# Attention and expert loops written out, with a deeper gather-ahead and a later scatter in the expert stage

## The chip, the cores and the metric

One core of one Trainium2 chip. The metric is the device time of one execution in microseconds (us). "Before" is the kernel as it stands, "after" is the changed one.

## The reference, cut to what matters

Two adaLN blocks on x of shape (2, 1024, 256), all in float32. Each block is `x = x + ga * attention(h)` and then `x = x + gb * ffn(h)`, with h a modulated layer norm.

```python
# block 0: 4 key groups x 4 query heads of 128, causal softmax over 1024 positions; dense ffn
# block 1: 16 heads from low-rank projections, causal; then a mixture of experts on all 2048 tokens:
logits = xf @ gate_w.T
scores = softmax(logits)
gate_vals, idx = top_k(scores, 6)                 # 64 experts, at most 128 rows for each
buf = full((64, 128), N); buf = buf.at[fe, pos].set(ft, mode='drop')
xe = xpad[buf]                                    # the rows of an expert (gather)
h = silu(einsum('ecd,eid->eci', xe, w1)) * einsum('ecd,eid->eci', xe, w3)
ye = einsum('eci,edi->ecd', h, w2)
routed = (ye[fe, pc] * keep * gate_vals).reshape(N, 6, 256).sum(axis=1)
z = silu(xf @ sw1.T) * (xf @ sw3.T) @ sw2.T       # shared expert
return routed + z
```

## The kernel before

All semaphores are written by hand; each engine (PE, ACT, DVE, POOL, SP) has its own program.

**Attention** (`attention(L)` on PE, ACT, DVE and POOL, for block L = 0 and 1). There are G * B = 8 groups of work n = g * 2 + b, for key group g and batch b. One group is a fixed list of steps (scores, exponentials, turning the probabilities, products with the values, projections of the next group in between), the same list for every group; only the last group leaves the projections ahead out. Each of the four engines runs g = 0, 1, 2 in a loop (`Fori(0, G - 1)`, two groups in the body: PE L555, ACT L770, DVE L989, POOL L1288) and g = 3 written out behind it. So there are two branches back in each block: from group 1 to group 2 and from group 3 to group 4. From group 5 to group 6 the loop is left, and from 6 to 7 the code is straight. The step that ends a tile of 128 rows is DVE's add into X at L969; there are 8 in each group.

**Experts.** The stage comes last but for the final sums. The 64 experts go in order e = 0 to 63, 128 row slots for each:

- POOL gathers the expert's rows from `h_rows` in HBM into `xe` (`gather`, L1344, an indirect DMA of 128 rows of 1 KB).
- PE turns them (`turn_rows`, L670), ACT copies them to `xeT` (L841), PE makes the two up products (`up`, L680, 12 matmuls), ACT takes the tanh (L846, L847), DVE multiplies (L1172 to L1180), PE makes the down product (`down`, L687 and L688). PE's order is up(e), turn_rows(e + 1), down(e - 1).
- ACT scales the result by the gate into `ys` (`scaled`, L863).
- POOL adds `ys` to the sums in HBM (`scatter`, L1351, an indirect DMA that accumulates). There are two sums, `routed_sum_0` for even and `routed_sum_1` for odd experts.
- SP keeps a ring of 8 experts' weights: the load for e + 8 (L359, L360; 544 KB) waits for down(e).

What binds the order: `xe` and `ys` have 4 places each. POOL issues gathers 0 to 3, and then for each e: wait for turn_rows(e), gather(e + 4), scatter(e). scatter(e) waits for `ys` of e and for the landing of scatter(e - 2), the last one to the same sum:

```python
            def scatter(e):
                pool.wait_ge(s_ys, e + 3)
                if e >= 2:
                    pool.wait_ge(s_add[e % 2], 16 * (e // 2))
```

ACT's `scaled(e)` waits for the landing of scatter(e - 4), so that the place in `ys` is free. PE runs experts 8 to 55 in a loop of 6 iterations, ACT experts 8 to 59 in one of 13, DVE experts 2 to 63 in one of 31.

**End.** When all scatters to the even sum have landed SP loads that sum into `accs`, then the odd one into `zall`; DVE adds them to X in 16 operations (L1193 to L1200), and SP stores X.

Of the kernel before, what the change touches and what calls it, by code (L numbers as in the profile page):

```python
# [9 lines left out]
ACT = mybir.ActivationFunctionType  # L10
AX = mybir.AxisListType

P = 128
B, T, M = 2, 1024, 256
# [3 lines left out]
G, HG = 4, 4  # L18
# [3 lines left out]
E, I, TOPK, CAP = 64, 176, 6, 128  # L22
# [4 lines left out]
OUT_TILES = NT // OUT_PARTS  # L27
RING = 8
LN_EPS, RMS_EPS, HYP_EPS, MAX_NORM = 1e-5, 1e-6, 1e-7, 0.99
L1_SCALE = float((128 + DR) ** -0.5)  # L30
# [90 lines left out]
def settle(eng, passed):  # L121


    eng.sem_inc(passed, 1)


def program(nc, a, out):
    with ExitStack() as ctx:
# [153 lines left out]
        s_hst = [sem(f"h_rows_stored_{u}") for u in range(2)]  # L282
        s_xe = [sem(f"expert_rows_{u}") for u in range(4)]
        s_lg, s_sh, s_sact, s_dv, s_shf, s_z, s_zf = (
# [93 lines left out]
        def _(pe):  # L378
# [61 lines left out]
            def attention(L):  # L440
# [223 lines left out]

            def turn_rows(e, w, gathers):
                v = w % 2
                pe.wait_ge(s_xe[w % 4], gathers * 16)
                pe.wait_ge(s_xc, e + 1)
                for k in range(KT):
                    last = tr(ptp[v][:, k * P:(k + 1) * P], xe[:, w % 4, k * P:(k + 1) * P], ident[:])  # L670
                last.then_inc(s_xt, 1)
# [17 lines left out]

            def expert_group(r, first=False, last=False):  # L690
                for u in range(RING):
                    e = r * RING + u
                    up(e, u % 2, u, r)
                    if not (last and u == RING - 1):
                        turn_rows(e + 1, u + 1, r * (RING // 4) + (u + 1) // 4 + 1)
                    if not (first and u == 0):
                        down(e - 1, (u + 1) % 2, (u - 1) % RING)

            pe.wait_ge(s_zf, NT + 1)
            pe.wait_ge(s_shf, NT + 2)  # L700
            pe.wait_ge(s_slot, 1)
            turn_rows(0, 0, 1)
            expert_group(0, first=True)
            with pe.Fori(1, E // RING - 1) as r:
                expert_group(r)
            expert_group(E // RING - 1, last=True)
            down(E - 1, 1, RING - 1)


        @block.scalar  # L710
        def _(act):
# [23 lines left out]
            def attention(L):  # L735
# [32 lines left out]
                for h in range(HG):  # L768
                    exponent(0, 0, h, h)
                with act.Fori(0, G - 1) as g:  # L770
                    for b in range(B):
                        group(g, b, False)
                for b in range(B):
                    group(G - 1, b, b == B - 1)

# [67 lines left out]
            def expert(e, w, first=False, last=False):  # L843
                v = w % 2
                act.wait_ge(s_gu, e + 1)
                af(eg[0:I2, v, P:2 * P], sco[v][0:I2, P:2 * P], ACT.Tanh, scale=0.5)  # L846
                af(eg[:, v, 0:P], sco[v][:, 0:P], ACT.Tanh, scale=0.5).then_inc(s_eg, 1)  # L847
                if not last:
                    rows_copy(e + 1, 1 - v)
                if not first:  # L850
                    scaled(e - 1, (w - 1) % 4)
# [12 lines left out]

            rows_copy(0, 0)
            for e in range(8):
                expert(e, e % 4, first=(e == 0))
            with act.Fori(2, E // 4 - 1) as it:
                for w in range(4):
                    expert(it * 4 + w, w)  # L870
            for e in range(E - 4, E):
                expert(e, e % 4, last=(e == E - 1))
            scaled(E - 1, 3)


        @block.vector
        def _(v):
# [49 lines left out]
            def attention(L):  # L927
# [60 lines left out]

                with v.Fori(0, G - 1) as g:  # L989
                    for b in range(B):  # L990
                        group(g, b)
                for b in range(B):
                    group(G - 1, b, last=True)

# [174 lines left out]
            def expert(e, w):  # L1169
# [5 lines left out]
                v.wait_ge(s_ed, e + 1)  # L1175
                if not isinstance(e, int) or e >= 2:
                    v.wait_ge(s_y, e - 1)
# [26 lines left out]
        def _(pool):  # L1204
# [25 lines left out]
            def attention(L):  # L1230
# [55 lines left out]
                for c in range(AHEAD):  # L1286
                    roped(0, 1, HEADS[L][c], np_ + c)
                with pool.Fori(0, G - 1) as g:  # L1288
                    for b in range(B):
                        group(g, b, False)  # L1290
                for b in range(B):
                    group(G - 1, b, b == B - 1)

# [49 lines left out]
            def gather(e):  # L1343
                gp.indirect_dma_start(xe[:, e % 4, :], None, hd,  # L1344
                                      bass.IndirectOffsetOnAxis(toku[:, e:e + 1], 0)).then_inc(s_xe[e % 4], 16)

            def scatter(e):
                pool.wait_ge(s_ys, e + 3)
                if e >= 2:
                    pool.wait_ge(s_add[e % 2], 16 * (e // 2))  # L1350
                gp.indirect_dma_start(accd[e % 2], bass.IndirectOffsetOnAxis(toku[:, e:e + 1], 0), ys[:, e % 4, :], None,  # L1351
                                      compute_op=ALU.add).then_inc(s_add[e % 2], 16)
# [94 lines left out]
```

## Time and profile before

| | us |
|---|---|
| median of the 3 timed runs | 2274.8 (2273.8 to 2282.37) |
| the profiled execution, its own time | 2268.73 |
| its span | 2266.9 |
| PE busy / POOL busy | 2046.8 (90%) / 1017.3 (45%) |

The span has these stages, in us from its start: set-up and the first layer norm to 109; attention of block 0 from 109 to 1043; dense ffn, third layer norm and low-rank rows to 1149; attention of block 1 to 1881; router and shared expert to 2014; experts to 2239; final sums and store to 2267. Busy time counts neither waits nor the issue of a DMA from SP; POOL's indirect DMAs do show as instructions of POOL, whose length is the time in which POOL makes the descriptors. "idle before <-" tells how long an engine did nothing before an instruction and what ended that.

### The profile page before, as it was taken

The numbers are of one execution on the slowest core, as the hardware profiler recorded it, in microseconds if no ns is written. First come the engines' busy times: TensorE is split into PE (matmuls) and PEld (weight loads), VectorE is DVE, ScalarE is ACT, GpSimd is POOL, SyncE is SP. The second block draws the span as 40 slices with busy tenths as digits, with TensorE's granted clock in tenths as the row PEclk, the third lists the DMA queues.
The fourth block names the chain that finished last, engine by engine and source line by source line (L and its number), as shares of the span: only waits on it lengthen the run. The fifth ranks groups of instructions, "written<-read, shape, count | busy, mean of one in ns | idle before, by whom it ended". The sixth has DMA issues, their size and how long they took to land.

```text
span 2266.9 us, 31433 instructions
## 1 busy us (share of the span) xinstructions
PE 2046.8 (90%) x9802; PEld 1283.2 (57%) x9802; DVE 1107.1 (49%) x2519; ACT 908.1 (40%) x2179; POOL 1017.3 (45%) x855
## 2 busy tenths in 40 slices
PE   8799999999999999997679999999999997988884
PEld 5555555555555556565445555555555556876662
DVE  4633433333343334344665656556656564763335
ACT  2143434344334334345444544444444442223331
POOL 1244444454545363602165443454435502667773
PEclk9899999999999999999689999999999998999997
DMA  6000000000000000000000000000000005029996
GB/s 226 10 1 1 22 0 2 0 22 1 2 1 22 1 1 0 1 28 0 0 1 1 1 1 1 1 2 1 1 1 1 1 15 177 20 69 241 244 243 172
DMA packets 47418, 86.85 MB, mean 38 GB/s; under 512 B 7728, under 2 KB 34352, under 8 KB 46640
## 3 DMA queue, kind: packets, MB, share of 16 engines
q1 hardware_dynamic: 34992, 68.26, 8.8%
q0 software_dynamic: 12288, 16.79, 4.4%
q8 instruction: 82, 1.34, 0.3%
q14 instruction: 56, 0.46, 0.1%
HBM read 67.86 MB, written 17.17 MB: 38 GB/s over the span
## 4 chain that ended last, share of the span: by engine, by line
PE 51%; issue 19%; POOL 17%; DVE 6%; DMA 4%; ACT 2%; SPq 1%; POOLq 0%; DVEq 0%; ACTq 0%
PE sco L465 13%; PE ps L517 10%; PE ps L506 7%; PE ps L450 6%; PE ps L540 5%; POOL big L1247 3%; POOL rtv L1245 3%; POOL rtv L1243 3%; POOL rtv L1241 3%; DMA routed_sum<-big,toku 3%; POOL routed_sum L1351 2%; PE ps L426 2%; PE ps L521 1%; PE ps L529 1%; POOL big L1344 1%
## 5 line engine op out<-in xcount | busy, mean ns | idle before, releaser
L1241 POOL TENSOR_TENSOR rtv<-big,att 128x512 f32<-128x512 f32 (+1 forms) x134 | 170.9, 1275 | 693.6 <-ACT big L746 682.3
L506 PEld LDWEIGHTS ps<-ident,big 128*128 128x128 f32 x2304 | 273.3, 141 | 191.2 <-issue 142.4
L740 ACT ACTIVATE big<-rtv,nmax 128x128 f32<-128x128 f32 (+7 forms) x256 | 198.1, 774 | 383.8 <-DVE nmax L935 383.8
L506 PE MATMUL ps<-ident,big 128*128 128x128 f32 x2304 | 328.0, 275 | 15.4 <-ACT big L740 10.6
L960 DVE COPY PTs<-ps 128x512 f32<-128x512 f32 x216 | 147.7, 684 | 359.8 <-PE ps L506 359.3
L465 PE MATMUL sco<-hT,big 128*128 128x512 f32 (+3 forms) x768 | 297.3, 508 | 17.0 <-issue 16.5
L517 PE MATMUL ps<-PTs,att 128*128 128x512 f32 x576 | 294.8, 593 | 0.0
L740 ACT ACTIVATE big<-Ss,nmax 128x128 f32<-128x128 f32 (+7 forms) x256 | 197.9, 773 | 185.8 <-DVE nmax L935 184.8
L935 DVE CUSTOM_DVE_ANT_0 rtv<-sco,rtv 128x128 f32<-128x128 f32 (+7 forms) x256 | 192.8, 753 | 110.9 <-PE sco L465 109.6
L935 DVE CUSTOM_DVE_ANT_0 Ss<-sco,rtv 128x128 f32<-128x128 f32 (+7 forms) x256 | 191.3, 747 | 64.5 <-PE sco L465 49.8
L465 PEld LDWEIGHTS sco<-hT,big 128*128 128x128 f32 x768 | 130.5, 193 | 136.0 <-issue 113.9
L465 PE MATMUL sco<-big 128*128 128x512 f32 (+3 forms) x512 | 189.9, 484 | 16.9 <-issue 14.2
L540 PE MATMUL ps<-att,OTs 128*128 128x256 f32 x768 | 188.2, 381 | 11.9 <-DVE OTs L965 11.9
L965 DVE TENSOR_TENSOR OTs<-ps,Rs 128x512 f32<-128x512 f32 (+1 forms) x128 | 71.4, 558 | 222.4 <-PE ps L517 137.8
L1247 POOL TENSOR_TENSOR big<-rtv 128x512 f32<-128x512 f32 (+1 forms) x134 | 171.2, 1278 | 10.5
L1245 POOL TENSOR_TENSOR rtv<-big,att 64x512 f32<-64x512 f32 (+1 forms) x134 | 171.0, 1276 | 10.5
L1243 POOL TENSOR_TENSOR rtv<-big,att 64x512 f32<-64x512 f32 (+1 forms) x134 | 170.7, 1274 | 10.5
L746 ACT ACTIVATE big<-ps 128x512 f32<-128x512 f32 x134 | 80.0, 597 | 225.4 <-PE ps L450 184.7
L465 PEld LDWEIGHTS sco<-big 128*128 128x128 f32 x512 | 95.2, 195 | 114.3 <-issue 106.0
L758 ACT ACTIVATE PTs<-ps 128x512 f32<-128x512 f32 x216 | 127.5, 590 | 80.1 <-PE ps L506 80.0
L540 PEld LDWEIGHTS ps<-att,OTs 128*128 128x128 f32 x768 | 136.1, 191 | 34.8 <-issue 21.7
L450 PE MATMUL ps<-hT,att 128*128 128x512 f32 x308 | 146.0, 597 | 1.5 <-DVE att L1048 1.5
(200 smaller groups left out, 2942.1 us busy)
## 6 DMA issues: line engine op xcount, KB each, us to landing
att<-in_we SPq DMA_DIRECT2D x64, 496.0 KB, 3.9
routed_sum<-big SPq DMA_DIRECT2D x2, 2176.0 KB, 16.6
vbig<-routed_sum SPq DMA_DIRECT2D x8, 512.0 KB, 8.6
big<-in_wmod SPq DMA_DIRECT2D x2, 1536.0 KB, 8.5
att<-in_we SPq DMA_DIRECT2D x64, 48.0 KB, 4.2
att<-in_wq SPq DMA_DIRECT2D x4, 640.0 KB, 4.0
h_rows<-big SPq DMA_DIRECT2D x17, 128.0 KB, 1.7
X<-in_x SPq DMA_DIRECT2D x1, 2048.0 KB, 12.0
```

Of the source, the lines that this page charges most:

```text
L450: last = mm(o, WQ[:, k, m, :], hT[:, k, cols], start=(k == 0), stop=(k == KT - 1))
L465: last = mm(o[:, c0:c1], QT[:, j, i * P:(i + 1) * P], k_rhs, start=True, stop=True)
L506: last_ = tr(ptp[c % 2][:, h * P:(h + 1) * P], Pr[:, i % 2, h, j * P:(j + 1) * P], ident[:])
L517: last_ = mm(OTp[:, :], Vs[:, j, :], PT[0][c % 2], start=(j == 0), stop=(j == i))
L540: last_ = mm(mis[:, 0:M], OTs[:, h * P:(h + 1) * P], WO[:, h, :], start=(h == 0), stop=(h == nh - 1))
L740: af(Pr[:, i % 2, j, 0:(i + 1) * P], Ss[c % 2][:, 0:(i + 1) * P], ACT.Exp, scale=-1.0, bias=nmax[:, c % 2:c % 2 + 1], accum_out=rsum[:, i ...
L935: ve.tensor_tensor_reduce(Ss[c % 2][:, 0:w], sco[c % 2][:, 0:w], causal[:, T - w:T], -1.0, 3.0e38, ALU.add, ALU.min, nmax[:, c % 2:c % 2 + ...
L960: ve.tensor_copy(PT[L][c % len(PT[L])], ptp[1][:, :]).then_inc(s["ptV"], 1)
L1241: gp.tensor_tensor(r[lo:P, 0, :], q[lo:P], rope[lo:P, 0, w], ALU.mult).then_inc(s["ropem"], 1)
L1243: gp.tensor_tensor(r[lo:mid, 1, :], q[mid:P], rope[mid:P, 1, w], ALU.mult).then_inc(s["ropem"], 1)
L1245: gp.tensor_tensor(r[mid:P, 1, :], q[lo:mid], rope[lo:mid, 1, w], ALU.mult).then_inc(s["ropem"], 1)
L1247: gp.tensor_tensor(q[lo:P], r[lo:P, 0, :], r[lo:P, 1, :], ALU.add).then_inc(s["qk"], 1)
```

## The change

- The attention loops of PE, ACT, DVE and POOL are written out: all 8 groups of each block are straight code. The groups themselves do not change.
- The expert loops of PE, ACT and DVE are written out for all 64 experts. The settling increment in `scaled` goes away with the register arithmetic.
- `xe` gets 8 places (`ROWS`) in the first 256 columns of eight value tiles (`vbig`), and `ys` gets 8 places in `big`.
- POOL issues gathers 0 to 7 first. Then for each e: wait for turn_rows(e), gather(e + 8), and scatter(e - 2) (`LAG`). The last ten scatters follow one another.
- ACT's `scaled(e)` waits for the landing of scatter(e - 8) in place of scatter(e - 4).

What does not change: the wait of a scatter for the landing of the one two before it, SP's ring of 8 weights, the final sums.

```diff
+ROWS, LAG = 8, 2
...
-        xe = big[:, 7680:8704].rearrange("p (u n) -> p u n", u=4)
+        xe = vbig[:, 0:ROWS, 0:M]
...
-        ys = big[:, 10752:11776].rearrange("p (u n) -> p u n", u=4)
+        ys = big[:, 10752:12800].rearrange("p (u n) -> p u n", u=ROWS)
...
-                with pe.Fori(0, G - 1) as g:
+                for g in range(G):
                     for b in range(B):
-                        group(g, b, False)
-                for b in range(B):
-                    group(G - 1, b, b == B - 1)
+                        group(g, b, g == G - 1 and b == B - 1)
...
+            for e in range(E):
+                up(e, e % 2, e % RING, e // RING)
+                if e + 1 < E:
+                    turn_rows(e + 1)
+                if e:
+                    down(e - 1, (e - 1) % 2, (e - 1) % RING)
...
-            def scaled(e, w):
+            def scaled(e):
                 act.wait_ge(s_y, e + 1)
-                if isinstance(e, int):
-                    if e >= 4:
-                        act.wait_ge(s_add[w % 2], 16 * (e // 2 - 1))
-                    gate = slots[:, 1, e:e + 1]
-                else:
-                    act.wait_ge(s_add[w % 2], e * 8 - (16 + 8 * (w % 2)))
-                    gate = slots[:, 1, bass.ds(e, 1)]
-                settle(act, s_passed)
-                af(ys[:, w, :], (OTp, mis)[w % 2][:, 0:M], ACT.Copy, scale=gate).then_inc(s_ys, 1)
+                if e >= ROWS:
+                    act.wait_ge(s_add[e % 2], 16 * ((e - ROWS) // 2 + 1))
+                af(ys[:, e % ROWS, :], (OTp, mis)[e % 2][:, 0:M], ACT.Copy, scale=slots[:, 1, e:e + 1]).then_inc(s_ys, 1)
...
-            expert(0, 0)
-            expert(1, 1)
-            with v.Fori(1, E // 2) as it:
-                for w in range(2):
-                    expert(it * 2 + w, w)
+            for e in range(E):
+                expert(e, e % 2)
...
-            for e in range(4):
+            for e in range(ROWS):
                 gather(e)
-            for e in range(E):
-                if e + 4 < E:
+            for e in range(E + LAG):
+                if e + ROWS < E:
                     pool.wait_ge(s_xt, e + 1)
-                    gather(e + 4)
-                scatter(e)
+                    gather(e + ROWS)
+                if e >= LAG:
+                    scatter(e - LAG)
```

## Rows read from the trace of the kernel before

**Rows 1.** The page: the span, and the chain that ended last by engine.
```profile
span 2266.9 us, 31433 instructions
...
PE 51%; issue 19%; POOL 17%; DVE 6%; DMA 4%; ACT 2%; SPq 1%; POOLq 0%; DVEq 0%; ACTq 0%
```

**Rows 2.** Windows, block 0, one group each: length, busy by engine, PEclk, DMA.
```profile
123.36:240.33 116.97, 113.57 (x449) 67.69 (x448) 45.00 (x106) 46.55 (x102) 54.48 (x45) 1.00 0.00 1
240.33:360.12 119.79, 114.01 (x449) 67.62 (x448) 44.81 (x107) 46.57 (x102) 54.50 (x45) 1.00 0.03 11
...
477.10:597.81 120.71, 115.40 (x449) 68.82 (x448) 44.90 (x106) 46.68 (x102) 54.49 (x45) 0.99 0.03 11
...
714.79:831.69 116.90, 113.58 (x449) 67.70 (x448) 44.82 (x107) 46.54 (x102) 54.50 (x45) 1.00 0.03 11
```

**Rows 3.** The same windows for block 1.
```profile
1253.91:1346.94 93.03, 87.13 (x448) 50.20 (x448) 53.33 (x109) 43.97 (x98) 44.93 (x38) 1.00 0.00 1
...
1437.70:1533.23 95.53, 89.56 (x448) 51.96 (x448) 53.41 (x107) 44.09 (x98) 44.90 (x38) 0.96 0.00 1
...
1624.00:1714.83 90.83, 86.84 (x448) 50.26 (x448) 53.33 (x107) 43.96 (x98) 43.17 (x37) 1.00 0.00 1
```

**Rows 4.** Timeline of PE where one group follows another.
```profile
348.71 1.12 PE L465 MATMUL sco<-big 128*128 128x256 f32 x4 [1.89 <-issue]
...
466.43 1.03 PE L465 MATMUL sco<-rtv,big 128*128 128x256 f32 x4
...
1522.14 2.07 PE L465 MATMUL sco<-hT,big 128*128 128x256 f32 x4 [2.83 <-issue]
```

**Rows 5.** Windows of the expert stage, columns as in rows 2.
```profile
2057.00:2222.00 165.00, 147.49 (x887) 107.63 (x886) 55.88 (x196) 61.92 (x197) 126.60 (x99) 0.99 0.94 238
...
2057.00:2112.00 55.00, 50.54 (x306) 36.50 (x304) 18.87 (x66) 21.09 (x66) 43.21 (x34) 1.00 0.96 245
```

**Rows 6.** DMA queues from 2057 to 2222: packets, MB, share of 16 engines.
```profile
q1 hardware_dynamic: 9896, 26.40, 47.8%
q0 software_dynamic: 9413, 12.86, 45.8%
```

**Rows 7.** Timeline of POOL at the start of the expert stage.
```profile
2014.95 2.96 POOL L1344 DMA_INDIRECT big<-h_rows,toku  x1 [6.70 <-DVE toku L1159]
...
2024.96 0.95 POOL L1344 DMA_INDIRECT big<-h_rows,toku  x1 [0.30 <-issue]
2029.22 1.63 POOL L1351 DMA_INDIRECT routed_sum<-big,toku  x1 [3.32 <-ACT big L863]
```

**Rows 8.** Timeline of POOL in the middle: scatters 8, 11 and 24, gather 13.
```profile
2057.00 1.59 POOL L1351 DMA_INDIRECT routed_sum<-big,toku  x1 [1.42 <-DMA routed_sum<-big,toku]
2058.90 0.99 POOL L1344 DMA_INDIRECT big<-h_rows,toku  x1 [0.30 <-issue]
...
2067.21 1.59 POOL L1351 DMA_INDIRECT routed_sum<-big,toku  x1 [0.94 <-DMA routed_sum<-big,toku]
...
2109.75 1.59 POOL L1351 DMA_INDIRECT routed_sum<-big,toku  x1 [0.30 <-issue]
```

**Rows 9.** Timeline of POOL at the end of the stage: scatters 60 and 62.
```profile
2230.05 1.57 POOL L1351 DMA_INDIRECT routed_sum<-big,toku  x1 [0.30 <-issue]
...
2235.25 1.55 POOL L1351 DMA_INDIRECT routed_sum<-big,toku  x1 [0.93 <-DMA routed_sum<-big,toku]
```

**Rows 10.** The chain in order of time: landings of scatters 6, 9 and 62.
```profile
2049.51 6.71 DMA routed_sum<-big,toku
...
2060.20 6.24 DMA routed_sum<-big,toku
...
2235.25 3.72 DMA routed_sum<-big,toku
```

**Rows 11.** Timeline of PE: the up products of experts 32 and 33.
```profile
2129.72 1.58 PE L680 MATMUL sco<-big,att 128*112 128x128 f32 x12
2132.51 1.58 PE L680 MATMUL sco<-big,att 128*112 128x128 f32 x12
```

More of the change, by code:

```diff
@@ L282, in program @@
         s_hst = [sem(f"h_rows_stored_{u}") for u in range(2)]
-        s_xe = [sem(f"expert_rows_{u}") for u in range(4)]
+        s_xe = [sem(f"expert_rows_{u}") for u in range(ROWS)]
         s_lg, s_sh, s_sact, s_dv, s_shf, s_z, s_zf = (
@@ L663, in _, with turn_rows @@
             outs = (OTp, mis)
-            def turn_rows(e, w, gathers):
-                v = w % 2
-                pe.wait_ge(s_xe[w % 4], gathers * 16)
+            def turn_rows(e):
+                v = e % 2
+                pe.wait_ge(s_xe[e % ROWS], e // ROWS * 16 + 16)
                 pe.wait_ge(s_xc, e + 1)
                 for k in range(KT):
-                    last = tr(ptp[v][:, k * P:(k + 1) * P], xe[:, w % 4, k * P:(k + 1) * P], ident[:])
+                    last = tr(ptp[v][:, k * P:(k + 1) * P], xe[:, e % ROWS, k * P:(k + 1) * P], ident[:])
                 last.then_inc(s_xt, 1)
@@ L688, in down @@
                 mm(outs[v][:, 0:M], ehT[0:I2, v, P:2 * P], ring2[:, u, :], start=False, stop=True).then_inc(s_y, 1)
[L690 to L697, printed above, removed]
             pe.wait_ge(s_zf, NT + 1)
@@ L701, in _ @@
             pe.wait_ge(s_slot, 1)
[L702 to L706, printed above, removed]
+            turn_rows(0)
+            for e in range(E):
[4 more added lines that the diff above has]
+                    down(e - 1, (e - 1) % 2, (e - 1) % RING)
             down(E - 1, 1, RING - 1)
@@ L769, in attention @@
                     exponent(0, 0, h, h)
-                with act.Fori(0, G - 1) as g:
+                for g in range(G):
                     for b in range(B):
-                        group(g, b, False)
-                for b in range(B):
-                    group(G - 1, b, b == B - 1)
+                        group(g, b, g == G - 1 and b == B - 1)
             act.wait_ge(s_wm, 32)
@@ L850, in expert @@
                 if not first:
-                    scaled(e - 1, (w - 1) % 4)
-            def scaled(e, w):
+                    scaled(e - 1)
+            def scaled(e):
                 act.wait_ge(s_y, e + 1)
-                if isinstance(e, int):
-                    if e >= 4:
-                        act.wait_ge(s_add[w % 2], 16 * (e // 2 - 1))
-                    gate = slots[:, 1, e:e + 1]
-                else:
-                    act.wait_ge(s_add[w % 2], e * 8 - (16 + 8 * (w % 2)))
-                    gate = slots[:, 1, bass.ds(e, 1)]
-                settle(act, s_passed)
-                af(ys[:, w, :], (OTp, mis)[w % 2][:, 0:M], ACT.Copy, scale=gate).then_inc(s_ys, 1)
-            rows_copy(0, 0)
[L866 to L873, printed above, removed]
+                if e >= ROWS:
+                    act.wait_ge(s_add[e % 2], 16 * ((e - ROWS) // 2 + 1))
+                af(ys[:, e % ROWS, :], (OTp, mis)[e % 2][:, 0:M], ACT.Copy, scale=slots[:, 1, e:e + 1]).then_inc(s_ys, 1)
+            rows_copy(0, 0)
+            for e in range(E):
+                expert(e, e % 4, first=(e == 0), last=(e == E - 1))
+            scaled(E - 1)
         @block.vector
@@ L987, in attention @@
                     maximum(0, 0, h)
-                with v.Fori(0, G - 1) as g:
+                for g in range(G):
                     for b in range(B):
-                        group(g, b)
-                for b in range(B):
-                    group(G - 1, b, last=True)
+                        group(g, b, last=(g == G - 1))
             v.wait_ge(s_ac, 1)
@@ L1175, in expert @@
                 v.wait_ge(s_ed, e + 1)
-                if not isinstance(e, int) or e >= 2:
+                if e >= 2:
                     v.wait_ge(s_y, e - 1)
@@ L1181, in expert @@
                                         ALU.mult, ALU.mult).then_inc(s_eh, 1)
-            expert(0, 0)
-            expert(1, 1)
-            with v.Fori(1, E // 2) as it:
-                for w in range(2):
-                    expert(it * 2 + w, w)
+            for e in range(E):
+                expert(e, e % 2)
             for c in range(OUT_PARTS):
@@ L1287, in attention @@
                     roped(0, 1, HEADS[L][c], np_ + c)
-                with pool.Fori(0, G - 1) as g:
+                for g in range(G):
                     for b in range(B):
-                        group(g, b, False)
-                for b in range(B):
-                    group(G - 1, b, b == B - 1)
+                        group(g, b, g == G - 1 and b == B - 1)
             copies("A")
@@ L1343, in gather @@
             def gather(e):
-                gp.indirect_dma_start(xe[:, e % 4, :], None, hd,
-                                      bass.IndirectOffsetOnAxis(toku[:, e:e + 1], 0)).then_inc(s_xe[e % 4], 16)
+                gp.indirect_dma_start(xe[:, e % ROWS, :], None, hd,
+                                      bass.IndirectOffsetOnAxis(toku[:, e:e + 1], 0)).then_inc(s_xe[e % ROWS], 16)
             def scatter(e):
@@ L1350, in scatter @@
                     pool.wait_ge(s_add[e % 2], 16 * (e // 2))
-                gp.indirect_dma_start(accd[e % 2], bass.IndirectOffsetOnAxis(toku[:, e:e + 1], 0), ys[:, e % 4, :], None,
+                gp.indirect_dma_start(accd[e % 2], bass.IndirectOffsetOnAxis(toku[:, e:e + 1], 0), ys[:, e % ROWS, :], None,
                                       compute_op=ALU.add).then_inc(s_add[e % 2], 16)
-            for e in range(4):
+            for e in range(ROWS):
                 gather(e)
-            for e in range(E):
-                if e + 4 < E:
+            for e in range(E + LAG):
+                if e + ROWS < E:
                     pool.wait_ge(s_xt, e + 1)
-                    gather(e + 4)
-                scatter(e)
+                    gather(e + ROWS)
+                if e >= LAG:
+                    scatter(e - LAG)
 def _layouts(np, z):
```

## The prediction

> **What bounds the kernel now.** I read the page first. The chain that ended last is half PE, and then "issue" and POOL [rows 1]. So two things have to be looked at: what PE waits for in attention, where it is nearly always busy, and what POOL does in the last stage.
>
> In attention I cut the trace into windows from the first X add (L969) of one group to that of the next. Block 0 gives 116.97 us for a group inside the loop body, 119.79 and 120.71 where the loop branches back, and 116.90 where group 5 leaves the loop for the written-out group 6 [rows 2]. Block 1 gives 90.83 for a written-out group, 93.03 and 95.53 at the branches [rows 3]. PE has 448 matmuls in each. So a group costs the same in a loop and written out; only the branch costs. The timeline of PE shows where: after the last product of the old group PE stands idle for 1.89 us with nothing to wait for, while the same step without a branch (466.43) has no idle time; in block 1 one such gap is 2.83 us, the matmuls behind it take 2.07 us where four normally take about 1.1, and the granted clock of that window falls to 0.96 [rows 2 to 4].
>
> In the expert stage POOL sets the pace. One expert costs it a gather (0.99 us and 0.30 of issue before it) and a scatter (1.59 and 0.30), 3.18 us in all [rows 8]. PE in an unhindered stretch does one in 2.79 us [rows 11]. From scatter 8 to scatter 24 there are 52.75 us, 3.30 for each of 16 [rows 8]. The excess over 3.18 comes from scatters that wait for a landing: scatter 8 waited 1.42 us, scatter 11 0.94, instead of the usual 0.30 [rows 8]. Scatter 6 landed 6.71 us after its start, scatter 9 6.24 [rows 10]; scatter 11 starts 7.01 us after scatter 9, so 0.77 us pass from landing to start. Two scatters of one sum can then not be closer than landing + 0.77, and POOL's own work puts them 2 x 3.18 = 6.37 apart: a landing above 5.6 us stalls POOL. The DMA engines are nearly full too, 0.96 of the time in the first third and 0.94 over the stage [rows 5]. That makes 0.458 x 165 / 50 = 1.51 us for a gather and a scatter, and 0.478 x 165 / 47 (47 weight loads are issued in that window) = 1.68 us for an expert's weights [rows 6], 3.19 together. POOL and DMA have almost the same floor.
>
> **Part 1, attention written out.** It removes four branches on each of four engines. PE's is the one on the path: (119.79 - 116.97) + (120.71 - 116.90) + (93.03 - 90.83) + (95.53 - 90.83) = 2.82 + 3.81 + 2.20 + 4.70 = **13.5 us** [rows 2, 3]. What is late next: nothing that the straight transitions do not already have, since the one from group 5 to 6 runs at 116.90 and 90.83. Lower bound: only PE's idle time goes, two gaps of 1.89 and two of up to 2.83, 9.4 us [rows 4]; upper bound 13.5. I take 13.5, because the straight windows contain the slow matmuls as well.
>
> The Trainium skill (Runtime: NRT & Kernel Launch, Instruction fetch mechanics) says that instructions are prefetched strictly in sequence and that a taken branch to a page no longer held stops the engine until that page has been fetched. By that rule the four gaps go and no new ones come, which is also what the straight windows show.
>
> **Part 2, the expert loops written out on PE, ACT and DVE.** I cost this at nothing. A branch delays PE, ACT or DVE by some 2 us once in several experts, and POOL is behind all of them. From now on scatter(e - 2) needs a `ys` that is two experts old, which is the cover. If it were gone, PE at 2.79 us would still be below POOL's 3.18. A gain is not excluded either: a few scatters of before waited for `ys`, some 2 us in all. It is inside the pace below.
>
> **Part 3, order of POOL.** The count of gathers and scatters is the same; only their places move.
> - Start. Gathers 0 to 3 are the same instructions in the same place, the first of 2.96 us; gather 4 starts at 2024.96 [rows 7]. Behind it come gathers 5 to 10 (scatter 0 is issued after gather 10), seven with gather 4, at 0.99 + 0.30 each. Scatter 0 then starts at 2024.96 + 7 x 1.29 = 2034.0 instead of 2029.22. The 3.32 us in which POOL waited for the first `ys` are used.
> - Middle. Scatters 0 to 53 each have a gather ahead. At a pace p, scatter 53 starts at 2034.0 + 53p. The floor is p = 3.18. The wait for the landing of the scatter two before stays. Nothing else holds POOL: turn_rows(e) and `ys` are several experts ahead, since PE finds rows gathered eight ahead. PE therefore asks for weights sooner, and the DMA engines have fewer pauses. The work until scatter 53 is 54 x 1.51 + 56 x 1.68 = 175.6 us of all engines, beginning with the first reload at about 2029; at a share of 0.96 that is 182.9 us, and scatter 53, whose own landing is the end of it, starts at about 2208. The pace of the stretch of before with the same share, 3.30, gives 2034.0 + 174.9 = 2208.9. I take p = 3.30. Bounds: 3.18 (no stall) gives 2202.5; every landing as late as scatter 6, (6.71 + 0.77) / 2 = 3.74, gives 2232.2.
> - End. Ten scatters follow without gathers (before: four). Before, scatter 60 to 62 took 5.20 us, though POOL needs only 2 x 1.89 = 3.78, because the landing still takes 3.72 + 0.77 = 4.49 or more [rows 9, 10]. So 1.89 for scatter 54, then eight of (4.49 to 5.20) / 2, middle 2.42: scatter 62 starts 21.3 us after scatter 53 (19.9 to 22.7). Part of what is won at the start is lost here: six more scatters at 2.42 instead of 1.89 cost 3.2 us.
> - Sum: 2208.9 + 21.3 = 2230.2, against 2235.25 for scatter 62 before [rows 9]: **5.1 us** less. What follows (load of the sums, DVE, store) hangs on that landing and does not change.
>
> ACT's wait moves from the landing of scatter(e - 4) to that of scatter(e - 8). Behind it on ACT are the tanh of the next expert and the copy of the next rows, so it holds PE, but only once PE is some eight experts ahead of the scatters; that costs POOL nothing. The longer rows of `xe` in the value tiles change no instruction's size.
>
> **Sum.** 13.5 + 5.1 = 18.6 us off the profiled execution of 2268.7 us gives 2250.1. The timed runs of before have a median 6.1 us above that execution; carried over, **2256 us**.
>
> **Rivals.**
> - A, the expert stage gives nothing (p = 3.38). For it: 3.38 is about the mean of the whole stage of before (scatter 8 at 2057.00 to 62 at 2235.25, 3.30), with the worse stretches. Scatter 62 starts at 2034.0 + 179.1 + 21.3 = 2234.4, 0.9 us less. Sum 14.4: 2260.
> - B, POOL at its floor. For it: after scatter 53's weights are in, landings take 3.7 us as scatter 62's does. Against: DMA would have to be busy all the time. 2202.5 + 19.9 = 2222.4, 12.9 less. Sum 26.4: 2248.
> - C, the other side: landings under a full DMA. PE is no longer held back by gathers, so a weight load is always queued beside each scatter, and every landing takes what scatter 6's did. p = 3.74, scatter 62 at 2232.2 + 21.3 = 2253.5, 18.2 us later; with attention's 13.5 the kernel is 4.7 us slower, 2279.5. It turns from a gain to a loss at p = 3.65, a landing of 6.5 us on average. The halfway case, p = 3.50, gives 2034.0 + 185.5 + 21.3 = 2240.8, 5.6 later, sum -7.9: 2267. Against: POOL still cannot issue more, so the demand over the stage is the same, and 6.71 us is near the longest of before. The Trainium skill (DMA: Bandwidth & Descriptors, Queues, rings and completion order) says that each DMA engine goes round its queues packet by packet. By that rule a scatter's packets take turns with weight packets whenever both are queued, which is the mechanism of C and also caps it.
> - D, writing out attention does not do what it says: the gaps come from the start of each iteration and not from the branch. Then the sum is 5.1: 2269.5. Against: the windows from group 5 to 6 are the same transition without a branch.
>
> **How the numbers follow.** Forecast 0.42 (p from 3.22 to 3.34), A 0.20, B 0.17, C 0.14 (0.11 of it with p up to 3.6), D 0.05, others 0.02. A measurement of this kernel can tell about 0.5% (11 us) from no change. Forecast, A and B are beyond it. C is within it up to about p = 3.8 and short of it below 3.44, so its cases are mostly "same"; D is "same". Faster 0.80, same 0.16, slower 0.04. The range goes from B, less the 6 us by which timed and profiled runs differed, to the worse half of C and D: 2244 to 2270.
>
> **What would show it.** Right: windows over the two branch places of each block at 117 and 91 us and no PE gap after L540 there; scatter 0 at about 2034 less 13.5; 3.30 us from scatter to scatter; ten last scatters about 2.4 apart; PE's turn_rows not waiting for a gather. Wrong: gaps of 2 us still in attention (D); landings mostly above 6 us (C); scatters at 3.19 (B). If POOL's first gathers after the fourth take 2 us instead of 0.99, scatter 0 is 7 us later and the stage's gain is gone.

## The result, and the profile after

The changed kernel takes 2259.1 us (median of 5, 2254.7 to 2262.0) against 2274.8 before; the ratio is 0.9925, 95% interval 0.9901 to 0.9948. Its profiled execution takes 2254.7 us with a span of 2252.9, 14.0 less than that of before. The forecast was 2256, the range 2244 to 2270.

The page after, the lines of [rows 1]:

```profile
span 2252.9 us, 28320 instructions
...
PE 70%; DVE 8%; POOL 6%; DMA 6%; issue 5%; ACT 3%; SPq 1%; DVEq 0%; POOLq 0%; ACTq 0%
```

Attention, windows from the first X add of a group to that of the next (length, busy by engine, PEclk, DMA share, GB/s), for the places of [rows 2, 3] where the loops branched back, and one in front of a group that was written out before too:

```profile
242.51:359.41 116.90, 113.58 (x449) 67.61 (x448) 44.84 (x106) 46.60 (x102) 54.50 (x45) 1.00 0.03 11
476.30:593.21 116.91, 113.58 (x449) 67.61 (x448) 44.84 (x107) 46.61 (x102) 54.48 (x45) 1.00 0.03 11
710.11:827.00 116.89, 113.56 (x449) 67.60 (x448) 44.83 (x106) 46.59 (x102) 54.47 (x45) 1.00 0.03 11
...
1248.85:1339.36 90.51, 86.76 (x448) 50.24 (x448) 53.29 (x107) 43.99 (x98) 42.82 (x37) 1.00 0.00 1
...
1429.87:1520.37 90.50, 86.76 (x448) 50.23 (x448) 53.30 (x107) 43.99 (x98) 43.16 (x37) 1.00 0.00 1
```

The groups at the former branches are now like their neighbours, and the clock is at its full level (2.4 GHz) in each of these windows. The timeline of PE at the first of these places has no gap behind L541 (it was L540), where [rows 4] had 1.89 us:

```profile
347.02 1.97 PE L541 MATMUL ps<-att,OTs 128*128 128x256 f32 x8 [0.88 <-DVE OTs L944]
348.83 1.03 PE L466 MATMUL sco<-big 128*128 128x256 f32 x4
```

Idle time was only a part of what the branches cost before. PE's four gaps there (1.89, 1.91, 2.55 and 2.83 us) add up to 9.2 us; most of the rest is in matmuls that took longer. Directly after the second and the fourth gap the granted clock of before stood at its lower level (1.2 GHz) for 3.4 and 6.8 us. Windows of before over these two stretches, in which PEclk is 0.50:

```profile
585.70:589.10 3.40, 3.40 (x11) 2.77 (x11) 0.94 (x5) 1.47 (x4) 2.36 (x4) 0.50 0.03 7
...
1521.00:1527.80 6.80, 5.66 (x14) 3.88 (x15) 2.38 (x5) 2.19 (x6) 4.72 (x6) 0.50 0.01 4
```

The changed kernel has no such stretch in attention.

The expert stage is another matter. Timeline of POOL at its start, answering to [rows 7]: the first gather, the fifth, the eleventh, scatter 0 (L1316 is the gather, L1323 the scatter):

```profile
2002.08 2.96 POOL L1316 DMA_INDIRECT vbig<-h_rows,toku  x1 [6.70 <-DVE toku L1136]
...
2012.09 0.95 POOL L1316 DMA_INDIRECT vbig<-h_rows,toku  x1 [0.30 <-issue]
...
2019.59 0.95 POOL L1316 DMA_INDIRECT vbig<-h_rows,toku  x1 [0.30 <-PE ps L669]
2020.84 1.63 POOL L1323 DMA_INDIRECT routed_sum<-big,toku  x1 [0.30 <-issue]
```

POOL no longer waits there. Scatter 0 starts 18.76 us after the first gather. Then the pace: windows from scatter 0 to 26 and from 26 to 53, and the DMA queues of the first, answering to [rows 5, 6]:

```profile
2020.84:2111.59 90.75, 85.95 (x550) 64.94 (x548) 34.42 (x120) 35.62 (x123) 67.10 (x52) 1.00 0.98 265
2111.59:2201.05 89.46, 82.08 (x491) 60.19 (x492) 31.35 (x110) 33.90 (x110) 69.67 (x55) 0.98 0.91 229
```

```profile
q1 hardware_dynamic: 6402, 17.12, 58.8%
q0 software_dynamic: 4894, 6.81, 39.0%
```

The first 26 scatters take 3.49 us each, the next 27 3.31, all together 3.40. In the first window the weight loads (q1) fill 58.8% of the DMA engines; in the same stretch of before, with a share of 0.96, they filled 48.8%, and 26 experts' weights were issued in it, against 31 in after. The window and that queue of before:

```profile
2029.22:2116.64 87.42, 78.52 (x477) 56.96 (x476) 30.08 (x105) 33.30 (x106) 67.11 (x52) 1.00 0.96 245
...
q1 hardware_dynamic: 5453, 14.67, 48.8%
```

The landings of the first window in the chain of after, answering to [rows 10]:

```profile
2068.82 6.54 DMA routed_sum<-big,toku
...
2083.05 7.49 DMA routed_sum<-big,toku
```

and the end, scatters 53, 54, 62 and 63 in POOL's timeline, answering to [rows 9]:

```profile
2201.05 1.59 POOL L1323 DMA_INDIRECT routed_sum<-big,toku  x1 [0.30 <-issue]
2202.94 1.57 POOL L1323 DMA_INDIRECT routed_sum<-big,toku  x1 [0.31 <-issue]
...
2221.12 1.55 POOL L1323 DMA_INDIRECT routed_sum<-big,toku  x1 [0.35 <-issue]
2223.77 1.55 POOL L1323 DMA_INDIRECT routed_sum<-big,toku  x1 [1.10 <-DMA routed_sum<-big,toku]
```

Scatter 62 starts 20.07 us after scatter 53.

**Where the 14.0 us of the two profiled executions are.** From the first X add to the last, block 0 has 6.95 us less (919.45 to 912.50) and block 1 8.52 less (718.44 to 709.92). The set-up before block 0 has 2.26 more (first X add at 125.62 instead of 123.36), the part between the blocks 0.25 less, the router stage 0.59 more. From first gather to scatter 62 it is 219.04 us instead of 220.30, 1.26 less, and what follows has 0.13 more. 6.95 + 8.52 - 2.26 + 0.25 - 0.59 + 1.26 - 0.13 = 14.0. The set-up is not the change's: over nine executions whose code is the same up to there, its end lies between 123.6 and 128.3, and over all fourteen that were profiled between 123.4 (before) and 128.8.

### The profile page after: what moved, and what is told of

Same layout as the page of the kernel before. It is cut to its first block, busy times and chain, and to the rows that moved or that the text cites. A ratio compares the mean times of both kernels' runs of the same rounds, so it can differ in the third digit from the quotient of the medians.

```text
span 2252.9 us, 28320 instructions
## 1 busy us (share of the span) xinstructions
PE 2037.9 (90%) x9802; PEld 1280.6 (57%) x9802; DVE 1108.1 (49%) x2519; ACT 905.4 (40%) x2179; POOL 1016.7 (45%) x855
## 4 chain that ended last, share of the span: by engine, by line
PE 70%; DVE 8%; POOL 6%; DMA 6%; issue 5%; ACT 3%; SPq 1%; DVEq 0%; POOLq 0%; ACTq 0%
PE sco L466 20%; PE ps L518 11%; PE ps L507 10%; PE ps L541 6%; PE ps L451 6%; PE ps L522 5%; DMA routed_sum<-big,toku 4%; PE ps L427 2%; PE ps L453 2%; PE sco L679 1%; PE ps L530 1%; DVE rtv L914 1%; POOL big L1221 1%; POOL rtv L1215 1%; POOL rtv L1219 1%
## 5 line engine op out<-in xcount | busy, mean ns | idle before, releaser
L466 PE MATMUL sco<-hT,big 128*128 128x512 f32 (+3 forms) x768 | 295.4, 505 | 11.7 <-issue 11.2
L541 PE MATMUL ps<-att,OTs 128*128 128x256 f32 x768 | 188.1, 381 | 12.0 <-DVE OTs L944 12.0
L541 PEld LDWEIGHTS ps<-att,OTs 128*128 128x128 f32 x768 | 135.9, 190 | 34.9 <-issue 21.7
```

The costliest lines, as they stand in the source:

```text
L466: last = mm(o[:, c0:c1], QT[:, j, i * P:(i + 1) * P], k_rhs, start=True, stop=True)
L541: last_ = mm(mis[:, 0:M], OTs[:, h * P:(h + 1) * P], WO[:, h, :], start=(h == 0), stop=(h == nh - 1))
```

## The experiments

Each run is named by what it changes. "Stage" is the time from the first gather to scatter 62, "pace" the mean time from one scatter to the next over scatters 0 to 53, "first half" the pace from scatter 0 to 26, "second half" from 26 to 53.

**Attention alone.** The loops of attention as in the change, the rest as before.

```diff
-                with pe.Fori(0, G - 1) as g:
+                for g in range(G):
                     for b in range(B):
-                        group(g, b, False)
-                for b in range(B):
-                    group(G - 1, b, b == B - 1)
+                        group(g, b, g == G - 1 and b == B - 1)
...
```

(the same on ACT, DVE and POOL)

> The attention loops alone are written out; the expert stage is that of before, loops and order. Theory 1 (the branches of attention are nearly the whole gain, the expert stage gives about 1 us): 13 to 15 us less than before, windows of 116.9 us for every group of block 0 and about 90.5 for block 1, and from the first gather to scatter 62 the 220.3 us of before. Rival (part of the gain is the new order of the expert stage, and the kernel's set-up gives the rest back): 8 to 10 us less than before.

Measured: 2258.7 us against 2277.0 beside it, ratio 0.9924 (0.9908 to 0.9941), the whole ratio of the change. Groups at 116.9 and 90.5, with one exception that has no branch in it: a window at the clock of 0.98 is 1.65 us longer than its neighbour.

```profile
1250.97:1343.12 92.15, 88.40 (x448) 50.83 (x448) 53.31 (x107) 43.99 (x98) 42.80 (x37) 0.98 0.00 1
1343.12:1433.62 90.50, 86.76 (x448) 50.23 (x448) 53.22 (x107) 44.10 (x98) 42.55 (x36) 1.00 0.00 1
```

The stage took 217.0 us here with the code of before, not the expected 220.3: a first sign that it varies from one execution to the next.

**Expert stage alone.** The changed kernel with attention's loops put back.

```diff
-                for g in range(G):
+                with pe.Fori(0, G - 1) as g:
...
```

(the same on ACT, DVE and POOL)

> The expert stage is the changed one, the attention loops are loops again. Theory 1 (attention is the whole gain): 0 to 4 us less than before, the four long groups are back (119.8, 120.7, 93.0, 95.5 us within 0.3). Rival (the gaps in attention come and go with the size of the program, and the expert stage gives some us by itself): 6 us or more less than before.

Measured: 0.9995 (0.9983 to 1.0006). The long groups are back: 119.6, 119.5, 94.1 and 94.6 us. Each differs by up to 1.2 us from before, where 0.3 was expected; their excess together is 12.4 us over the neighbours. Stage 226.1 us. So the rival falls: over 12 timed executions the expert stage gives nothing that stands out from the noise.

**Old order, straight code.**

```diff
-ROWS, LAG = 8, 2
+ROWS, LAG = 4, 0
...
-        ys = big[:, 10752:12800].rearrange("p (u n) -> p u n", u=ROWS)
+        ys = big[:, 10752:10752 + ROWS * M].rearrange("p (u n) -> p u n", u=ROWS)
```

> All loops written out as in the changed kernel, but four places for gathered and scaled rows, gathers four ahead and each scatter in its old place. It differs from the run with attention alone in the expert loops (and in where the gathered rows lie). Theory 1 (the expert loops were off the path, POOL sets the pace): first gather to scatter 62 in 219 to 221 us, pace from scatter 8 to 53 of 3.36 us, timed the same as attention alone within 2 us. Rival (the branches of PE and ACT now and then made a scatter late): 216 us or less, and 3 us or more faster than attention alone.

Measured: 2259.9 us, 0.9921 (0.9904 to 0.9937), stage 221.4 us, and 3.41 us from scatter to scatter between 8 and 53; both are a little above what was expected, and 1.2 us of time lie between this run and attention alone. Writing out the expert loops of PE, ACT and DVE gives nothing that can be seen, as the sum had it.

**Eight places, no lag, and six places, lag of two.**

```diff
-ROWS, LAG = 8, 2
+ROWS, LAG = 8, 0
```

> The changed kernel with each scatter in its own turn again (no lag of two), gathers still eight ahead. Theory 1 (PE far ahead keeps weight loads queued beside each scatter, so landings get late, and the lag itself does nothing): pace of scatters 3.40 us as in the changed kernel, scatter 0 about 2.6 us earlier, eight scatters at the end without gathers in place of ten; first gather to scatter 62 in 218 to 220 us, the changed kernel's 219.0 within 1. Rival (the lag matters because scaled rows come late without it): stalls of a microsecond and more on scaled rows in the first ten scatters and 3 us or more slower than the changed kernel.

Measured: 0.9917 (0.9900 to 0.9935), stage 219.4 us, pace 3.42, scatter 0 2.5 us earlier, much as expected. The lag does nothing that can be seen.

```diff
-ROWS, LAG = 8, 2
+ROWS, LAG = 6, 2
...
-        ys = big[:, 10752:12800].rearrange("p (u n) -> p u n", u=ROWS)
+        ys = big[:, 10752:10752 + ROWS * M].rearrange("p (u n) -> p u n", u=ROWS)
```

> The changed kernel with six places in place of eight, gathers six ahead, the lag of two kept. Theory 1 (how far PE can run ahead sets how full the DMA engines are early on): PE gets at most some six experts ahead, pace between 3.34 and 3.38 us, scatter 0 2.6 us earlier, first gather to scatter 62 in 216 to 218 us, 1 to 3 us better than the changed kernel's 219.0. Rival (the landings are late because of POOL's own traffic, whatever PE does): pace 3.40, and 219 us again.

Measured: 0.9909 (0.9892 to 0.9926), stage 222.2 us, pace 3.46. Both expected paces are missed, upward. This run decides nothing between the two theories, since the next one shows how far one execution can miss.

**The changed kernel once more**, unchanged.

> The changed kernel once more, unchanged, for how far one execution's expert stage differs from another's. If the landings are random, first gather to scatter 62 lies anywhere from 217 to 222 us and the start of block 0 moves by a microsecond or two; if they are not, 219.0 and 125.6 come back within 0.3.

Measured: stage 224.7 us and not 219.0, pace 3.50, first X add at 126.42. The stage of one and the same kernel differs by 5 us and more from one execution to the next. So only groups of executions can be compared. With the code or the order of before there are five (the profile before, the two runs above and the two below that keep the old experts); with eight places there are five (after, again, experts alone, no lag, and the run with pieces below):

| | first half, us | second half, us |
|---|---|---|
| old order, 5 executions | 3.30 to 3.46 | 3.33 to 3.43 |
| eight places, 5 executions | 3.49 to 3.56 | 3.31 to 3.45 |

The first half is slower with eight places in every execution, by 0.13 us on the mean (3.52 against 3.39); the second is not. Three other measures of the first half split in the same way. The weight loads move 14.5 to 14.7 MB in the old order and 16.3 to 17.1 MB with eight places: PE asks for them sooner. The mean landing is 5.2 to 5.5 us in the five executions with the old order and 5.7 to 6.0 in the five with eight places (from the semaphore updates), and the weight loads fill 48.8 to 50.8% of the DMA engines against 54.8 to 58.8%. In the second half it is the other way round for the weights, 48.1 to 49.9% against 41.0 to 47.8%: what is loaded early need not be loaded late. Six places gave a pace of 3.38 and then 3.53, with landings of 5.7 us and a weight share of 55.9% in the first half.

Over the whole stage the five old ones have a mean of 220.7 us and the five with eight places 222.2, so the 1.3 us that the profiled execution won are inside the spread.

**Four sums.** A scatter then waits for the landing of the one four before it. The two new sums are never loaded, so half the experts are missing from the output.

```diff
                 pool.wait_ge(s_ys, e + 3)
-                if e >= 2:
-                    pool.wait_ge(s_add[e % 2], 16 * (e // 2))
-                gp.indirect_dma_start(accd[e % 2], ...
+                if e >= 4:
+                    pool.wait_ge(s_add[e % 4], 16 * (e // 4))
+                gp.indirect_dma_start(accd[e % 4], ...
```

> The changed kernel with four sums in HBM in place of two, so that a scatter waits for the landing of the one four before it. The last two sums are filled and scattered into but never loaded, so half of the experts' contributions are left out of the output, and the end of the kernel is as long as before. Theory L (the pace is set by the wait for the landing): the pace falls from 3.40 to 3.20-3.25 us and the ten last scatters are 1.89 us apart, first gather to scatter 62 in 206 to 210 us. Rival F (the DMA engines are full, the wait only shows it): landings grow to 8 us and more, pace 3.33 or above in the first half.

Measured: stage 204.6 us, 14 to 22 less than the five executions with eight places and two sums. The window from about scatter 0 to 53, and POOL's timeline in it:

```profile
2031.00:2198.00 167.00, 161.37 (x1025) 121.60 (x1025) 64.88 (x227) 68.20 (x228) 135.25 (x105) 1.00 0.98 265
```

```profile
2100.66 1.59 POOL L1324 DMA_INDIRECT routed_sum<-big,toku  x1 [0.31 <-issue]
2102.56 0.99 POOL L1317 DMA_INDIRECT vbig<-h_rows,toku  x1 [0.30 <-PE ps L670]
2103.85 1.59 POOL L1324 DMA_INDIRECT routed_sum<-big,toku  x1 [0.30 <-issue]
```

Pace 3.19 from the first scatter to the last with a gather: POOL's own floor, not one stall, with the DMA engines busy 0.98 of the time. The landings of the first half are as late as with two sums (5.9 us on the mean of those that the trace can tell, against 6.0 in after); they only do not matter. Theory L stands and F falls: a full DMA did not slow the pace, the wait for landings did. The whole kernel gained less (2250.1) because two more zero fills of 2176 KB stand ahead of the rows of h: POOL's wait for the landing of a row store grew from 12.9 to 25.1 us, and the first gather came 9.6 us later.

**Light weights.** Reloads cut to 256 of 992 columns, so that experts 8 to 63 compute mostly with the weights of the first eight; every compute engine has the same instructions.

```diff
-                    sp.dma_start(ring[:, u, :], a["we"][r * RING + u]).then_inc(s_ew[u], 16)
+                    sp.dma_start(ring[:, u, 0:M], a["we"][r * RING + u][:, 0:M]).then_inc(s_ew[u], 16)
```

> The changed kernel with the reloads of the expert weights cut to their first 256 columns (a quarter of the large load), so experts 8 to 63 compute with mostly the weights of the first eight: it takes away traffic and nothing else. Theory L+F (weight traffic beside the scatters makes landings late, and late landings stall POOL): landings at 4 to 4.5 us throughout, no stall, pace 3.19, scatter 0 to 53 in 169 us; first gather to scatter 62 in 207 to 209 us. Rival (POOL's own gathers and scatters, or the length of an accumulating transfer, make the landings late): landings still 5 us and more, pace 3.3 or above.

Measured: stage 208.2 us, pace 3.19.

```profile
2021.00:2190.00 169.00, 165.11 (x1042) 124.75 (x1042) 66.51 (x232) 68.40 (x231) 136.68 (x106) 0.99 0.72 141
```

With the DMA share at 0.72 the landings come at 4.0 us on the mean, against 6.0 in the first half of after, and up to scatter 53 none stalls POOL. So it is the weight traffic beside them that makes landings late, and late landings that stall POOL. The last ten scatters, which have no gathers between them, still start 2.25 us apart: even a landing of 3.9 us makes POOL wait there, as (3.9 + 0.73) / 2 is 2.3 and POOL needs under 1.9 for a scatter.

**Whose branch is it in attention?** Two kernels: written out on PE alone, and on the three others alone.

```diff
-                with pe.Fori(0, G - 1) as g:
+                for g in range(G):
...
```

> The kernel before with the attention loops written out on PE alone; ACT, DVE and POOL keep theirs. Theory P (PE's own branch makes the gap): all groups at 116.9 to 117.0 us in block 0 and 90.5 to 91.0 in block 1. Rival (each engine's branch costs its 2 us, and another's shows as soon as PE's is gone): the four long groups stay 1 to 3 us long, with PE waiting for an engine instead of for nothing.

Measured: nothing is gained (2273.1 against 2274.4 beside it, one execution). The four windows, and what DVE and PE did at the first of them:

```profile
244.03:365.31 121.28, 115.33 (x449) 68.40 (x448) 44.80 (x106) 46.59 (x102) 54.44 (x45) 0.99 0.03 11
482.21:603.64 121.43, 115.44 (x449) 68.03 (x448) 44.80 (x106) 46.59 (x102) 54.46 (x45) 0.99 0.03 10
1258.90:1351.81 92.91, 86.96 (x448) 50.24 (x448) 53.32 (x109) 43.87 (x98) 45.02 (x38) 1.00 0.00 1
1442.51:1536.96 94.45, 89.29 (x448) 51.61 (x448) 53.31 (x107) 43.91 (x98) 44.96 (x38) 0.96 0.00 1
```

```profile
353.94 0.42 DVE L933 CUSTOM_DVE_ANT_0 rtv<-sco,rtv 128x256 f32<-128x256 f32 x1 [2.98 <-issue]
```

```profile
354.43 0.80 PE L465 MATMUL sco<-big 128*128 128x256 f32 x1 [2.62 <-DVE nmax L933]
```

PE passes straight on and then waits 2.62 us for DVE's maximum, whose own branch cost it 2.98. It is the same at the other three places: DVE stands 2.8 to 3.1 us with nothing to wait for, and PE then waits 1.6 to 2.7 us for it. The rival stands.

```diff
-                with act.Fori(0, G - 1) as g:
+                for g in range(G):
...
```

(the same on DVE and POOL; PE keeps its loop)

> The counterpart: the loops written out on ACT, DVE and POOL, PE keeps its loop. Theory P: the four long groups stay as before, 2 to 5 us over the rest. Rival: they shrink to less than half of their excess.

Measured: windows of 118.89, 118.91, 92.95 and 95.72 us, an excess of 11.2 over straight groups against 13.5 before (the same sum gives 14.9 for PE alone); PE has its gap again, 1.66 to 3.09 us at the four places. That is what theory P expected of this run, and the rival's "less than half" is missed.

```profile
352.58 0.69 PE L465 MATMUL sco<-big 128*128 128x256 f32 x2 [1.66 <-issue]
```

From first X add to last, both blocks together, attention takes 1637.9 us in before, 1638.3 with PE alone, 1634.7 with the three others and 1622.4 in after (1636.8 in expert stage alone, which has the loops of before). So one half of the edit gives nothing and the other 2 to 3 us; both together give all of it.

The trace also shows loads of instructions at such a branch. Of the queues that carry instructions (packets, MB, share of the 16 engines) two are at work there: q8 and q14 in before (345 to 352), q14 alone where PE is written out (347 to 355), q8 alone where only PE loops (345 to 353), and neither in the changed kernel (345 to 352).

```profile
q8 instruction: 2, 0.03, 2.0%
q14 instruction: 2, 0.02, 0.5%
...
q14 instruction: 2, 0.02, 0.7%
...
q8 instruction: 2, 0.03, 1.5%
```

**A version that beats both.** POOL also waited 12.9 us for the landing of a row store at the start of the router stage, in before and after alike; from the list of POOL's waits in after:

```profile
POOL big L1296 <- DMA h_rows<-big: 12.9, 1, 12.9
```

The store stood behind the first eight experts' weights and two zero fills on SP's queue. The first version sends these in pieces behind each tile's store, with two sums:

```diff
-            for u in range(RING):
-                sp.dma_start(ring[:, u, :], a["we"][u]).then_inc(s_ew[u], 16)
...
+            for t in range(NT + 1):
+                if t < NT:
+                    sp.wait_ge(s_hrow, t + 3)
+                    sp.dma_start(hd[t * P:(t + 1) * P, :], hrow[:, t % 2, :]).then_inc(s_hst[t % 2], 16)
+                for u in range(len(accd)):
+                    sp.dma_start(accd[u][t * P:(t + 1) * P, :], zero).then_inc(s_pad, 16)
+                if t < NT and t % 2 == 0:
+                    sp.dma_start(ring[:, t // 2, :], a["we"][t // 2]).then_inc(s_ew[t // 2], 16)
...
```

> The changed kernel with another order on SP at the start of the router stage: the zero fill of the two sums (2176 KB each) and the first eight experts' weights no longer go out ahead of the rows of h, but in pieces behind each tile's store (128 KB of each sum per tile, one expert's weights every second tile). POOL waited 12.9 us for the landing of a row store there, in before and after alike. Expected: that wait falls below 1 us, the first gather starts 10 to 13 us earlier, the expert stage stays at 219 to 226 us, and the kernel is 10 to 13 us faster than the changed one. Rival (the wait was hidden behind PE and DVE work of the stage): under 3 us.

Measured: 2245.6 us, 0.9873 (0.9840 to 0.9905) of before. The wait of 12.9 us is gone. The first gather starts at 1989.7 instead of 2002.1, and the stage takes 221.9 us.

The second version has three sums as well:

```diff
-                if e >= 2:
-                    pool.wait_ge(s_add[e % 2], 16 * (e // 2))
+                if e >= 3:
+                    pool.wait_ge(s_add[e % 3], 16 * (e // 3))
...
+            for c in range(OUT_PARTS):
+                w = slice(c * OUT_TILES, (c + 1) * OUT_TILES)
+                v.wait_ge(s_ew[c], 32 * (E // RING) + 32)
+                link(ve.tensor_tensor(zall[:, w, :], zall[:, w, :], third[:, w, :], ALU.add))
...
```

> As the run before it, and with three sums in HBM in place of two, expert e into sum e mod 3, each scatter waiting for the landing of the one three before; all three are loaded and added at the end with the same 16 operations of DVE. Theory L (the landing wait is what is left to gain in the expert stage): pace 3.19 us, last ten scatters 1.9 apart, first gather to scatter 62 in 204 to 206 us, the end 2 to 6 us longer for the third load; 12 to 17 us faster than the two sums, 23 to 30 us faster than the changed kernel. Rival (the end eats it): within 5 us of the two sums.

Measured: 2234.0 us, ratio 0.9818 (0.9786 to 0.9849), 25 us less than the changed kernel. Scatters 0 to 53, and the last ones:

```profile
2008.30:2177.43 169.13, 163.41 (x1037) 122.82 (x1037) 65.35 (x228) 68.62 (x228) 136.83 (x107) 1.00 0.99 263
```

```profile
2190.49 1.55 POOL L1321 DMA_INDIRECT routed_sum<-big,toku  x1 [0.30 <-issue]
2192.35 1.55 POOL L1321 DMA_INDIRECT routed_sum<-big,toku  x1 [0.30 <-DMA routed_sum<-big,toku]
2194.20 1.55 POOL L1321 DMA_INDIRECT routed_sum<-big,toku  x1 [0.30 <-issue]
```

169.13 us for 53 scatters is 3.19 each, the last are 1.86 apart, and the stage takes 204.7. The third load costs 6.3 us at the end (38.07 from scatter 62 to the end, against 31.73). Against two sums it gains 11.6 us, a little under the 12 expected.

## Why the prediction was right, and where it was not

- **Part 1, attention: right in its sum, wrong in whose branch it is.** 13.5 us were predicted from the four long windows; the sum of all windows came out 15.5 us lower. The rest is that the other groups became a little shorter too: in block 1 from about 90.8 to 90.5, the written-out ones included, and in block 0 by under 0.1; why they did stays open. Rival D is out, as attention alone gives 0.9924 and the old loops alone bring the long groups back. But the step "PE's is the one on the path" failed. Either PE's branch alone or DVE's is enough for a gap of 1.6 to 3.1 us; the prediction held only because the change takes away all four. The Trainium skill (Runtime: NRT & Kernel Launch, Instruction fetch mechanics) says that each engine has a small instruction memory and that its sequencer fetches the next page over a DMA queue of its own. The trace agrees: DVE has 2.98 us of issue time at its own branch though PE has none, and the q14 packets remain while the q8 packets are gone. The reason for taking the upper bound was also misread: straight windows do not contain the slow matmuls (86.84 us of PE busy in the straight window of [rows 3] against 89.56 at the fourth branch). Those came with the branches and went with them.
- **Part 2, the expert loops at nothing: right**, 0.9921 against 0.9924.
- **Part 3, start: right**, 18.76 us from first gather to scatter 0 against 19.0 predicted. **End: right**, 20.07 against 21.3.
- **Part 3, middle: this term was mis-sized.** The pace was put at 3.30 us and was 3.40, and 3.50 in the second execution. It was taken from a good stretch of before, scatters 8 to 24, on the argument that the DMA share was the same. The mean of before over scatters 0 to 53 was 3.38, and the text of rival A quotes 3.30 for a stretch that includes the fast tail, which is not a pace at all. More to the point, the pace does not follow from the DMA share: 0.98 goes with 3.49 in after, with 3.19 with four sums. It follows from landings past the limit of 5.6 us, and it ends as soon as the wait for them is taken away. There the mechanism of rival C was at work, and the first half shows it in all five executions with eight places: PE runs ahead, weight packets fill 58.8% instead of 48.8%, and the landings are later (6.0 us on the mean against 5.3 in before, by the semaphore updates). C had it for the whole stage; it lasts for half. The term cost 53 x 0.10 = 5.3 us in the profiled execution, of which a start 0.3 and an end 1.2 shorter than predicted gave some back; the stage gave 1.3 us there instead of 5.1, and nothing that shows over 12 timed executions.
- **The total came close partly by chance** (2256 against 2259.1), because misses of both signs met. In the profiled execution attention gave 2 us more, the expert stage 4 less, the set-up took 2.3 us that no step had, and the other parts 0.5; that execution was forecast at 2250.1 and took 2254.7. The 6.1 us that were added for the timed runs were 4.4 in the changed kernel. They rest on a profiled execution of before with the shortest set-up of all (123.4 us).
- The lower end of the range should be 2242 by its own rule (2248 less 6), not 2244; nothing hangs on that.

That eight places cause the slower first half by way of PE's lead is shown as far as the weights asked for, their share and the landings move together in all ten executions, and as lighter weights take the late landings away. No run took the lead away with everything else kept. The run with six places has the larger share and the later landings, but the pace of the old order (3.38 in the first half, 3.53 in the second); one execution neither confirms nor refutes it.

## What to carry to other kernels

In this kernel the queue of accumulating transfers is paced by the longer of what POOL needs to issue them and (landing + 0.77 us of wake-up) / number of independent sums. Looking further ahead with gathers does not touch the second term, and here it made it worse in the first half, because PE, set free, asked for its weights sooner; one more sum removed the wait. A prediction about a loop has to look at every engine that runs it: here PE's own branch cost it 1.7 to 3.1 us and DVE's own 2.8 to 3.1, and PE is held up by whichever is left. What ACT's or POOL's own branch costs no run shows. Written out on PE alone the loop gave nothing, on the three others 2 to 3 us, on all four 15.5.

## What the runs showed that was not expected

- Writing a loop out on PE alone gained nothing at all: the branch windows were 121.3 and 121.4 us in block 0, 1.5 and 0.7 more than in before. The granted clock fell to its lower level at both places, in before at one of them.
- DMA engines busy 0.98 to 0.99 of the time still carried the full traffic at POOL's floor of 3.19 us per expert. Here a full share alone was no sign of a bound.
- The expert stage of the changed kernel took 219.0, 224.7 and 226.1 us in three executions, that of before 217.0 to 224.1 in four, while the written-out attention repeated to 0.2 us in both blocks but for one dip of the granted clock. A gain of a few us in this stage can't be read from one execution.
- One experiment's by-product was the larger gain: POOL waited 12.9 us for a store of 128 KB that stood behind fills and loads on the same queue, and putting these into pieces brought the first gather 12.4 us forward; the ratio to before went from 0.9925 to 0.9873.
